# Layer norms started inside the last turns of three windowed attentions, and local tables made ahead of ALiBi

**Trace summary.** The page is one execution under the profiler, slowest core; times in us unless marked ns, Lnnn a source line. Parts: engine busy times, 40 slices in busy tenths (PEclk is TensorE's granted clock), DMA queues, the critical chain, the costliest instruction groups (busy, mean ns, idle before and its releaser), DMA issues.

```text
span 1458.0 us, 28042 instructions
## 1 busy us (share of the span) xinstructions
PE 1211.5 (83%) x10482; PEld 702.7 (48%) x10482; DVE 1048.9 (72%) x2453; ACT 861.2 (59%) x2065; POOL 633.1 (43%) x614
## 2 busy tenths in 40 slices
PE   7876048769999999999678999986898868789868
PEld 5333048724555555555324666652555533555533
DVE  3455842259999999999432899994888844788844
ACT  4573002235666666666557888874888843788852
POOL 1021037625655656655200232233877711777720
PEclk8996558969999999999889999998999989999999
DMA  9002106430000000000200000000000000000000
GB/s 320 1 0 58 55 14 210 163 93 1 1 1 1 1 1 2 1 1 1 101 0 1 2 2 2 2 2 31 2 2 2 2 0 0 2 2 2 2 1 29
DMA packets 20869, 40.68 MB, mean 28 GB/s; under 512 B 4051, under 2 KB 13787, under 8 KB 20094
## 3 DMA queue, kind: packets, MB, share of 16 engines
q1 hardware_dynamic: 18686, 37.15, 7.4%
q0 software_dynamic: 2048, 1.74, 0.6%
HBM read 33.17 MB, written 6.55 MB: 27 GB/s over the span
## 4 chain that ended last, share of the span: by engine, by line
PE 50%; DVE 30%; issue 9%; ACT 6%; POOL 3%; DMA 2%; SPq 0%; DVEq 0%; POOLq 0%; ACTq 0%
DVE soft L1210 7%; PE bank L1442 5%; PE bank L1430 4%; DVE bank L1199 4%; PE bank L1420 4%; PE bank L1448 4%; PE bank L2044 3%; DVE rope_part L1190 3%; PE pair L1609 2%; PE bank L204 2%; DVE rope_part L1189 2%; PE pair L1799 2%; PE bank L1802 2%; PE pair L1822 2%; PE bank L1799 2%
## 5 line engine op out<-in xcount | busy, mean ns | idle before, releaser
L1266 POOL TENSOR_TENSOR rope_part<-rope_part,rope_tab 128x512 f32<-128x512 f32 x64 | 82.2, 1285 | 146.2 <-DVE rope_part L1190 146.1
L1210 DVE TENSOR_SCALAR soft<-soft,exp_inv 128x128 f32<-128x128 f32 (+1 forms) x192 | 137.4, 768 | 2.3
L1144 ACT ACTIVATE soft<-bank,neg_max 128x512 f32<-128x512 f32 (+2 forms) x192 | 100.5, 535 | 64.7 <-DVE neg_max L1199 64.1
L1495 POOL TENSOR_TENSOR win_soft_alibi<-win_soft_alibi,win_inv_alibi 128x384 f32<-128x384 f32 x64 | 51.7, 827 | 173.0 <-DVE win_inv_alibi L1479 172.9
L1983 POOL TENSOR_TENSOR win_part<-win_part,scaled_tab 128x512 f32<-128x512 f32 x64 | 81.2, 1269 | 87.4 <-DVE win_part L1928 87.2
L1156 ACT ACTIVATE softT<-bank 128x512 f32<-128x512 f32 x160 | 93.6, 612 | 26.5 <-PE bank L1086 26.5
L1086 PE MATMUL bank<-ident,soft 128*128 128x128 f32 x640 | 99.7, 279 | 1.9 <-ACT softT L1156 1.9
L1072 PE MATMUL bank<-k_rope,q_rope 64*128 64x512 f32 (+3 forms) x384 | 97.3, 478 | 1.6 <-POOL k_rope L1271 1.6
L1086 PEld LDWEIGHTS bank<-ident,soft 128*128 128x128 f32 x640 | 74.1, 142 | 49.9 <-issue 42.7
L1455 ACT ACTIVATE win_soft_local<-bank,win_neg_max_local,rq 128x128 f32<-128x128 f32 x256 | 92.8, 474 | 1.2 <-DVE win_neg_max_local L1939 1.2
L1199 DVE CUSTOM_DVE_ANT_0 bank<-bank,att_mask 128x512 f32<-128x512 f32 (+2 forms) x192 | 91.6, 515 | 0.0
(11 more groups left out here) (390 smaller groups left out, 3405.4 us busy)
## 6 DMA issues: line engine op xcount, KB each, us to landing
moe_w<-in_moe_w SPq DMA_DIRECT2D x8, 960.0 KB
y_tok<-in_moe_w SPq DMA_DIRECT2D x8, 960.0 KB, 5.0
y_dram<-zeros SPq DMA_DIRECT2D x8, 256.0 KB
htok_dram<-htok SPq DMA_DIRECT2D x2, 1024.0 KB
y_tok<-y_dram SPq DMA_DIRECT2D x8, 256.0 KB, 5.0
att_w<-in_att_w SPq DMA_DIRECT2D x1, 1536.0 KB, 7.5
att_w<-in_local_w SPq DMA_DIRECT2D x1, 1536.0 KB, 8.8
wmod<-in_wmod SPq DMA_DIRECT2D x1, 1152.0 KB, 7.4
```

The costliest lines, as they stand in the source:

```text
L1144: nc.scalar.activation(soft[par][:, hd, TILE_AT[t]:TILE_AT[t] + keys(t)], score_bank(u, s, hd)[:, at:at + keys(t)], ACT.Exp, scale=-1.0, b ...
L1210: last = nc.vector.tensor_scalar(p, p, exp_inv[:, par, n:n + 1], None, ALU.mult)
L1266: nc.gpsimd.tensor_tensor(rope_part[2 * piece + 1][:, :], rope_part[2 * piece + 1][:, :], rope_tab[:, 2 * piece + 1, :], ALU.mult).then_in ...
L1495: nc.gpsimd.tensor_tensor(a["soft"][u % 2][:, js, :], a["soft"][u % 2][:, js, :], a["inv"][:, u % 2, js].unsqueeze(2).to_broadcast([128, 4 ...
```

**Old kernel.**

| what | value |
|---|---|
| time, median of 3 runs | 1460.09 us (1457.41 to 1467.95) |
| the profiled execution: its own time | 1459.86 us |
| its span in the profile | 1458.0 us |
| TensorE busy | 1211.5 us (83%) |
| VectorE busy | 1048.9 us (72%) |
| ScalarE busy | 861.2 us (59%) |
| GpSimd busy | 633.1 us (43%) |
| chain that ended last | TensorE 50%, VectorE 30%, issue 9%, ScalarE 6%, GpSimd 3% |

**Task.**

```python
h = _layernorm(x, axis=-1) * (1 + ca) + sa
x = x + ga * _L3_attn_ref(h, ...)          # ALiBi attention, 16 heads
h = _layernorm(x, axis=-1) * (1 + cb) + sb
x = x + gb * _L3_ffn_ref(h, ...)           # two times _layer
...
def _layer(x, wqkv, qs, ksc, wo, lg, lb, w1, b1, w2, b2):
    h = shift_token(x)
    q, k, v = jnp.split(h @ wqkv, 3, axis=-1)
    q = l2norm(q) * qs
    k = l2norm(k) * ksc
    q, k = rotary_xpos(q, k)
    o = local_attention(q, k, v)
    x = x + o @ wo
    h = shift_token(x)
    h = (h - mu) / jnp.sqrt(var + 1e-05) * lg + lb
    a, g = jnp.split(h @ w1 + b1, 2, axis=-1)
    x = x + (a * jax.nn.gelu(g, approximate=False)) @ w2 + b2
    return x
```

**Patch.** The norm is split into steps for one row (centred, variance on TensorE; squared, root on ScalarE; normed on VectorE), and the steps of rows 0 to 2 are written into the last turns (`left` counts the turns to the end) of ALiBi and of both local layers. Only row 3, and the end of row 2, come behind the last turn. The shifts of rows 0 to 2 go into the turns of the local layers with 4, 3 and 2 left. TensorE's wait for the shifts of all rows becomes a wait for one row; the MLP starts its first two products around the centring and variance of row 3, and uses other PSUM banks. The casts of identity and mask and the first layer's tables are made before ALiBi instead of after it; for that, `shifted`, the tables and the masks keep their memory through both attentions, and the MLP's input moves to `htok`. The diff, cut:

```diff
+        def ln_centred(pe, k, b):
+            n = 4 * k + b
+            src = shifted[:, b, PAD:TP] if k >= 8 else x[:, b, :]
+            if k == 0:
+                pe.wait_ge(sem(f"rows_loaded{b}"), 16)
+            else:
+                name, count = x_written(k, b)
+                pe.wait_ge(sem(name), count)
+            if n >= 3:
+                pe.wait_ge(sem("ln_normed"), n - 1 if n >= 30 else n - 2)
+            pe.matmul(ln_bank(n), centre[:, :], src, start=True, stop=True).then_inc(sem("ln_centred"), 1)
...
         def alibi_pe(pe):
...
             for s in slots(W):
+                left = W.units - s
                 on(W, scores, s + 1)
                 on(W, transpose, s, 0)
                 on(W, transpose, s, 1)
+                if left == 2:
+                    pe.wait_ge(sem("win_log"), W.after()["win_log"])
+                    ln_variance(pe, 7, 0)
                 on(W, output, s - 1)
+                if left == 2:
+                    pe.wait_ge(sem("win_q"), W.after()["win_q"])
+                    ln_centred(pe, 7, 1)
+                if left == 1:
+                    ln_variance(pe, 7, 1)
                 on(W, project, s + 3)
                 on(W, values, s)
+                if left == 3:
+                    pe.wait_ge(sem("win_q"), W.at("win_q", W.units - 1))
+                    ln_centred(pe, 7, 0)
+                if left == 1:
+                    ln_centred(pe, 7, 2)
                 on(W, square_sums, s + 3)
+            ln_variance(pe, 7, 2)
+            ln_centred(pe, 7, 3)
+            ln_variance(pe, 7, 3)
...
         def alibi_act(act):
...
             for s in slots(W):
+                left = W.units - s
                 on(W, log, s + 2)
                 on(W, root, s + 2)
                 on(W, transposed, s, 0)
                 on(W, transposed, s, 1)
+                if left == 2:
+                    ln_squared(act, 7, 0)
                 on(W, exps, s + 1, 0)
                 on(W, square, s + 3)
                 on(W, exps, s + 1, 1)
+                if left == 2:
+                    ln_root(act, 7, 0)
+                    ln_squared(act, 7, 1)
+                if left == 1:
+                    ln_root(act, 7, 1)
+                    ln_squared(act, 7, 2)
+            ln_root(act, 7, 2)
+            ln_squared(act, 7, 3)
+            ln_root(act, 7, 3)
...
         def alibi_dve(dve):
...
             for s in slots(W):
+                left = W.units - s
                 on(W, heads, s - 1)
+                if left < 2:
+                    ln_normed(dve, 7, 1 - left)
                 on(W, bias, s + 1, 0)
...
                 on(W, inverse, s + 1, 1)
+            for b in range(B):
+                if b >= 2:
+                    ln_normed(dve, 7, b)
+                    shift_h(b - 2)
+            shift_h(2)
+            shift_h(3)
...
         def local_pe(pe, l):
...
                 w = att_w[:, LP * l + p, piece, :]
+                if piece == 0 and p == 0:
+                    pe.wait_ge(sem("shifted"), 8 * l + b + 1)
                 if piece == 0 and u:
                     pe.wait_ge(sem("win_log"), W.at("win_log", u, -1))
+                elif piece == 0 and l:
+                    pe.wait_ge(sem("mlp_added"), 3)
+                elif piece == 0:
+                    pe.wait_ge(sem("ln_normed"), 31)
                 if piece == 1 and u:
                     pe.wait_ge(sem("win_v_read"), W.at("win_v_read", u))
+                elif piece == 1:
+                    pe.wait_ge(sem("ln_normed"), 32 + 4 * l)
...
             for s in slots(W):
+                left = W.units - s
                 on(W, scores, s + 1)
                 on(W, transpose, s, 0)
                 on(W, project, s + 2, 1)
                 on(W, query_sums, s + 2)
                 on(W, transpose, s, 1)
                 on(W, key_sums, s + 2)
+                if left == 2:
+                    pe.wait_ge(sem("win_log"), W.after()["win_log"])
+                    ln_variance(pe, k, 0)
                 on(W, output, s - 1)
+                if left == 2:
+                    pe.wait_ge(sem("win_v_read"), W.after()["win_v_read"])
+                    ln_centred(pe, k, 1)
+                if left == 1:
+                    ln_variance(pe, k, 1)
                 on(W, project, s + 2, 2)
                 on(W, project, s + 3, 0)
                 on(W, values, s)
+                if left == 3:
+                    ln_centred(pe, k, 0)
+                if left == 1:
+                    ln_centred(pe, k, 2)
+            ln_variance(pe, k, 2)
...
         def local_act(act, l):
...
             for s in slots(W):
+                left = W.units - s
                 on(W, transposed, s, 0)
                 on(W, square, s + 2, 1)
                 on(W, query_log, s + 2)
                 on(W, transposed, s, 1)
+                if left == 2:
+                    ln_squared(act, k, 0)
                 on(W, exps, s + 1, 0)
                 on(W, exps, s + 1, 1)
                 on(W, key_log, s + 2)
...
                 on(W, square, s + 3, 0)
                 on(W, take_values, s + 2)
                 on(W, query_root, s + 2)
+                if left == 2:
+                    ln_root(act, k, 0)
+                    ln_squared(act, k, 1)
+                if left == 1:
+                    ln_root(act, k, 1)
+                    ln_squared(act, k, 2)
+            ln_root(act, k, 2)
+            ln_squared(act, k, 3)
+            ln_root(act, k, 3)
...
         def local_dve(dve, l):
...
             for s in slots(W):
+                left = W.units - s
                 on(W, rotate, s + 2, 0)
                 on(W, maxes, s + 1, 0)
                 on(W, heads, s - 1)
+                if left < 2:
+                    ln_normed(dve, k, 1 - left)
                 on(W, maxes, s + 1, 1)
                 on(W, scaled_maxes, s + 1, 0)
                 on(W, scaled_maxes, s + 1, 1)
                 on(W, rotate, s + 2, 1)
+                if 2 <= left < 5:
+                    shift_dve(dve, 4 - left)
                 on(W, sums, s + 1, 0)
                 on(W, add, s - 1)
                 on(W, inverse, s + 1, 0)
                 on(W, sums, s + 1, 1)
                 on(W, inverse, s + 1, 1)
                 on(W, key, s + 2)
+            dve.wait_ge(sem("pair_added"), W.after()["pair_added"])
+            shift_dve(dve, 3)
+            ln_normed(dve, k, 2)
+            ln_normed(dve, k, 3)
...
         def mlp_pe(pe, l):
...
+            pe.wait_ge(sem("mlp_loaded"), 32)
             up(0)
-            for f in range(3 * B):
+            ln_centred(pe, 8 + l, 3)
+            up(1)
+            ln_variance(pe, 8 + l, 3)
+            down(0)
+            for f in range(1, 3 * B):
                 if f + 1 < 3 * B:
                     up(f + 1)
...
         def _(act):
...
             alibi_act(act)
-            ln_act(act, 7)
             for l in range(2):
                 local_act(act, l)
-                ln_act(act, 8 + l)
                 mlp_act(act, l)
...
         def _(dve):
...
             kv_dve(dve)
-            alibi_dve(dve)
-            ln_dve(dve, 7)
-            for b in range(B):
-                dve.wait_ge(sem("h_ready"), 28 + b + 1)
-                shift_dve(dve, b)
             dve.wait_ge(sem("local_loaded"), 64)
-            dve.wait_ge(sem("local_cleared"), 7)
             nc.vector.tensor_copy(ident_bf[:, :], ident[:, :]).then_inc(sem("mask_ready"), 1)
             nc.vector.tensor_copy(mask_bf[:, :], mask_in).then_inc(sem("mask_ready"), 1)
             scale_tables(dve, 0)
+            alibi_dve(dve)
             for l in range(2):
                 local_dve(dve, l)
-                dve.wait_ge(sem("pair_added"), layers[l].after()["pair_added"])
-                for b in range(B):
-                    shift_dve(dve, b)
                 if l == 0:
                     scale_tables(dve, 1)
-                ln_dve(dve, 8 + l)
                 mlp_dve(dve, l, (lambda b: final_dve(dve, b)) if l else (lambda b: shift_dve(dve, b)))
...
         def _(pe):
...
             alibi_pe(pe)
-            ln_pe(pe, 7, after_all=True)
+            pe.wait_ge(sem("local_loaded"), 64)
             for l in range(2):
                 local_pe(pe, l)
-                ln_pe(pe, 8 + l, after_all=True)
                 mlp_pe(pe, l)
```

More of the change, by code:

```diff
@@ L67, in adaln_blocks @@
         scope = [ExitStack()]
+        under = []
         def tmp_sb(name, shape, dt=F32):
@@ L134, in adaln_blocks @@
         htok = sb("htok", [128, TILES, C])
+        ctx.callback(lambda: under[0].close())
         ctx.callback(lambda: scope[0].close())
@@ L168, in adaln_blocks, with x_written, ln_bank, ln_variance @@
         block = ctx.enter_context(nc.Block())
[L171 to L179, removed]
+        def x_written(k, b):
+            if k >= 8:
+                return "shifted", 8 * (k - 8) + 4 + b + 1
+            if k == 5:
+                return "pair_added", (PAIRS + 1) * (b + 1)
+            if k == 7:
```

(105 more changed lines are left out.)

23 lines of the change are left out of this document (4 added, 19 removed).

**Estimate beforehand.** Nothing was taken as throughput-bound: at three turns from an attention onward, all engines stand in one chain of norms, shifts and tables. Savings 11 + 11 + 12 + 3 - 6 = 31 us gave 1429 us, range 1418 to 1442.

**Outcome.** Faster: a run takes 2.1% less time than it did.

The changed kernel takes 1431.71 us (median of 10 runs, 1429.21 to 1435.73); the kernel before took 1461.06 us beside it (1456.31 to 1470.25). The ratio is 0.9789, with a 95% interval of 0.9763 to 0.9814. The profiled execution took 1432.35 us, its span is 1430.5 us.

The account below looks back on a forecast made before the run.

Parts of the forecast that it names:

- After ALiBi: From ALiBi's last add to the local layer's first rotary product: 9 us estimated to remain of 20.1, so 11 saved.
- After the layers: From each local layer's last add to the MLP's first gated product: about 9 us left, saving about 11 and 12.
- Between first MLP and second layer: The projection no longer waits for the last shift (1.74 us idle) and follows a busy TensorE: 3 us saved.
- Tables and casts ahead of ALiBi: Moved ahead of ALiBi they cost nothing, since VectorE stood idle for 4.76 us there.
- the disturbed last turns: TensorE waits in order for ScalarE's square ahead of an output product: 2 us lost per attention, 6 in all.
- The strongest way to the other side: Ordered waits in three turns of each attention cost 47 us against 37 gained, about 1470 us; slower had chance 0.02.
- the norm's round trip: The 5.2 us from last add to first normed row, feared exposed in three turns of each attention.

**Why the prediction was right, and where it was not.**

The main cause of the 29 us is that after each attention's last add only the work of the last batch row, and the end of the row before it, is left. The way from the last add to the next stage's first product fell from 20.10 to 8.94 us after ALiBi, from 21.11 to 10.55 after the first local layer and from 20.99 to 9.48 after the second. No single part does it. With the norms of rows 0 to 2 put back behind the last turns, in three PSUM banks, the kernel still took 1436.6 us; with the shifts put back as well 1448.7; the kernel before 1461.9 beside them. So waits by row, the MLP's new order and the tables bring the first part, the shifts inside the turns the second, and the norms inside the turns the last: by the medians 13, 12 and 5 us, by the ratios to the kernel before (0.9894, 0.9841, 0.9789) 15, 8 and 8. Each of these ratios has an interval of 4 to 10 us either way, so how the last 16 us divide between shifts and norms is not settled by the times. By the traces, at the places where each acts, the norms inside the turns are worth 10.7 us and the shifts 4.6. The norms must stand inside the turns for all that, as long as they have two banks only: with them behind the turns in the changed kernel's two banks it took 1459.4 us.

The step-by-step account, with what the prediction said:

- After ALiBi it took 9 us to be left of 20.1, so 11 saved. The trace has 8.94, so 11.2. Right.
- After the layers it expected 11 and 12. The first gated product came 10.6 and 11.5 us earlier against the last add. But the MLP behind lost 2.0 and 0.7 us until its last update, a term that the sum did not have. What moved is TensorE's return from idling. In the kernel before it makes the first two up-products only when all norms are done, eight matmuls in 5.37 us with a granted clock of 0.66 (1195 to 1200), ahead of the first gated product, and the first down-product's pair behind it takes 1.02 us. In the changed kernel these up-products stand around the norm of row 3; then TensorE is idle for 5.31 us until the first gated product, and behind it works with a granted clock of 0.53 (1182 to 1188): 2.08 us for that pair, 3.62 us for the four matmuls of the third up-product that took 1.88 (rows below).
- Between first MLP and second layer it expected 3 us; 2.8 were saved (4.44 to 1.67).
- Tables and casts ahead of ALiBi were to cost nothing, which they did: 5.51 us from the last key product to the first query product in the kernel before, 5.50 after. It counted them as saved in full; with them put back behind ALiBi the way from the last add grew by 2.9 us, yet the kernel took 1432.2 us against 1431.7, in four runs that spread over 8 us, so no run shows these 2.9 us in the time.
- For the disturbed last turns it took 6 us, 2 for each attention, from TensorE's ordered wait for ScalarE's square; no row gave the 2 us. In ALiBi this wait is what happened: 2.4 us, and all of it came back when row 0's variance was moved behind the values, the kernel taking 1428.5 us. In the layers this step failed: the loss was 1.0 and 1.6 us, but moving the variance brought nothing there. The traces point to the shifts instead: in the turns without norms they cost 2.5 and 2.1 us from the 13th key product to the last add against a kernel with neither in them (46.73 and 46.32 against 44.18 and 44.19).
- The first units of the first layer lost 2.7 us, which the prediction did not have at all. This goes with a fall of TensorE's clock, told below. It cannot be put down to the change: two kernels with the same code up to there, with the norms and with norms and shifts put back in three banks, took 45.11 and 47.57 us for this stretch.

In the sum the misses of its own terms, up to 1.0 us each, cancel, which is luck: the places that it named saved 31.0 us net of the last turns where it had 31. The 5 to 6 us lost behind them it did not have. From the last key product ahead of ALiBi the change saves 26.0 us in the traces; the medians of ten runs differ by 29.4. Where the rest of that difference lies stays open; single executions spread over 14 us in the kernel before and over 12 in the changed one (1423.61 to 1435.73). So that the time came out 2.7 us from the forecast 1429 is in part luck as well.

The strongest way to the other side was that the waits expose the norm's round trip in three turns of each attention. One turn of ALiBi showed it, with 2.4 us.

The timeline of the changed kernel at the places where it loses:

```profile
972.38 0.75 DVE L1743 SCALAR_TENSOR_TENSOR x<-bank,mod,x 128x512 f32<-128x512 f32 x1
...
977.85 0.59 ACT L228 ACTIVATE ln_square<-pair 128x512 f32<-128x512 f32 x1
...
978.54 1.10 PE L204 MATMUL pair<-ln_square,mean 128*128 128x512 f32 x2 [1.32 <-issue]
...
979.48 1.02 PE L1456 MATMUL bank<-win_out_alibi,moe_w 128*128 128x512 f32 x2
...
980.53 0.75 DVE L1743 SCALAR_TENSOR_TENSOR x<-bank,mod,x 128x512 f32<-128x512 f32 x1 [2.51 <-PE bank L1456]
...
993.15 1.14 POOL L277 TENSOR_SCALAR h<-ln_norm,mod 128x512 f32<-128x512 f32 x1 [2.88 <-DVE ln_norm L258]
...
993.39 0.42 DVE L1812 COPY shifted<-h 64x512 f32<-64x512 f32 x1
...
1016.86 0.54 PE L1418 MATMUL bank<-mask_bf,ident_bf 64*64 64x512 bf16 x4 [2.27 <-DVE win_k L2034]
...
1017.12 1.98 PE L1428 MATMUL bank<-win_k,win_q_local 64*64 64x64 f32 x48
...
1141.53 1.36 POOL L2079 TENSOR_TENSOR win_part<-win_part,scaled_tab 128x512 f32<-128x512 f32 x1 [1.42 <-DVE win_part L2015]
...
1141.77 1.41 DVE L1812 COPY shifted<-h 64x512 f32<-64x512 f32 x1
...
1182.18 2.08 PE L2152 MATMUL pair<-win_part,w 128*128 128x512 f32 x2 [5.31 <-DVE win_part L2192]
...
1184.05 3.62 PE L2141 MATMUL bank<-htok,w 128*85 128x512 f32 x4
```

The same products in the kernel before, of which the last two rows answer to the last two above:

```profile
1194.99 5.37 PE L2044 MATMUL bank<-win_soft_local,w 128*128 128x512 f32 x8 [2.21 <-issue]
...
1200.19 1.02 PE L2052 MATMUL pair<-win_part,w 128*128 128x512 f32 x2
...
1201.05 1.88 PE L2044 MATMUL bank<-win_soft_local,w 128*85 128x512 f32 x4
```

The first five rows show the wait: the add at 980.53 follows its output product at 979.48, which stands in TensorE's order behind the variance at 978.54, which waited for the square at 977.85; the add before was at 972.38, 8.15 us earlier.

The two rows at 1141.53 and 1141.77 show what the layers' loss goes with: while GpSimd multiplies for 1.36 us, half a shift takes VectorE 1.41 us. It happens to the shifts of rows 0 and 1 in both layers (1141.77, 1151.87, 1356.98 and 1367.07), 1.0 us too long each time. The same line's instructions (times of one in ns: least, median, most):

```profile
L1812 DVE COPY shifted<-h x16: 424/425/1410, 993.4 to 1387.2; 64x512 f32<-64x512 f32 x16
```

In the kernel before all 16 of them took 424 to 426 ns: 12 stood where GpSimd was idle, and 4, behind ALiBi, beside its scaling and clearing. The Trainium skill says in "SBUF — State Buffer", section "Who interferes with whom", that a copy on VectorE in a mode that uses two ports takes a port pair that GpSimd needs too, and: "Whoever issues first gets the shared pair for the whole instruction; the other **fully blocks** (not throttle)." Beside the product the trace agrees: it began 0.24 us earlier, at 1141.53 and until 1142.89, and the copy ended 0.29 us after it. Behind ALiBi the trace does not agree: there GpSimd's scaling of a row began 0.24 us before the same copy (993.15 and 993.39), and the copy still took 0.42 us, while the scaling took 1.14 us against 0.77 with no copy beside it. So a copy is long beside some GpSimd work and not beside other; that the port is the cause was not tested by a run of its own.

**What to carry to other kernels.**

At a handoff between stages, list what really depends on the last piece of work, and look for the shared resource that forces the rest into line: here the rows' shifts and the semaphores for all rows as much as the norms. When a part is put back to measure it, check that it gets the buffers it had; with two PSUM banks in place of three the same norms lost the whole gain. Work that is written into turns should not stand, in an engine's order, between a step and a result of another engine (2.4 us here), and a copy on VectorE that is moved beside GpSimd's work should be measured again there: beside a product it took 1.41 us here in place of 0.42.

**What the runs showed of the hardware.**

TensorE's clock fell for one stretch of the first local layer in the changed kernel and not in the kernel before, after the same idle time. The 48 score products of a unit took 1.98 us at 1017.12, after 2.27 us of waiting for the key; in the kernel before they took 1.10 us after 2.27 us of the same wait, at 1026.36. The granted clock from 1014 to 1020 was 0.75, and 1.00 in the kernel before from 1023 to 1029. The first rotary product to the 5th key product took 47.91 us in that trace, 45.1 to 45.3 in the kernel before and in two of the experiments, and 46.8 to 47.9 in the four others. Which of two equal waits will be followed by the lower clock, no run here shows. The Trainium skill tells in "TensorE: Matmul & The Clock Gate", section "HAM oscillation — how this bites in real kernels", how a long wait between bursts of matmuls makes the next burst start at the lower clock, 1.2 of 2.4 GHz. The trace agrees behind a longer wait: after the 5.31 us without work ahead of the first MLP's down-product, its pair took 2.08 against 1.02 us.
